# Latent projections as three float16 products of split weights and rows

## The edit

The weights of the latent projections and their rows are split into a float16 high and low part, and each product becomes three: high by high, high by low, low by high. Per tensor a bound is needed first: during the key projection the weights are read once more in 20 pieces of up to 1,024 columns, and ScalarE sums the absolute values of each row of a piece; the largest sum gives the scale. The weights themselves are loaded earlier (behind the loads for the output projection, and between and after the last broadcasts of key scales), and GpSimd scales and splits them in 19 pieces, three instructions a piece (one piece has four), in one chain. The jobs wait for the pieces instead of the loads. VectorE makes the low parts of the normalised rows and of the latents; the evictions apply the scale back. The eight ropes move to follow the odd jobs 9 to 23.

```diff
+XN_SCALE = 512.0
+QC_SCALE = 2.0 ** -17
...
+TENSORS = ("dq", "dkv", "kr", "qr", "uq", "uk", "uv")
+WIDTHS = dict(dq=4 * DCQ, dkv=4 * DCV, kr=4 * NH * DR, qr=3 * NH * DR, uk=NH * DH, uq=3 * NH * DH, uv=NH * DH)
+SPLIT_ORDER = ("dq", "dkv", "kr", "qr", "uk", "uq", "uv")
+WPIECE = 1024
+MOST_CHUNKS = 6
+BOUND_PIECES = [(name, c) for name in SPLIT_ORDER for c in range((WIDTHS[name] + WPIECE - 1) // WPIECE)]
+BOUND_IN = (0, 4, 1, 3, 3, 3, 3, 3)
...
+        def split_home(c):
+            home = o_ctx + 77824 if c == 0 else o_ctx + 4 * WPIECE * (c - 1)
+            return at(home, [2, WPIECE], F16)
...
+        def piece_parts(c):
+            out = []
+            for name in SPLIT_ORDER:
+                lo = max(mla_at[name], c * WPIECE)
+                hi = min(mla_at[name] + WIDTHS[name], (c + 1) * WPIECE)
+                if lo < hi:
+                    out.append((name, lo - mla_at[name], hi - mla_at[name], lo % WPIECE))
+            return out
...
-            r = n - (UQ0 - 1)
-            return r if 0 <= r < NROPE else None
+            r = (n - QR0 - 3) // 2
+            return r if n % 2 and 0 <= r < NROPE else None
...
+        need_w = {0: last_piece("dq"), 1: last_piece("dkv"), KR0: last_piece("kr"), QR0: last_piece("qr"),
+                  UK0: last_piece("uk"), UQ0: last_piece("uq", QC * WPIECE), UQ0 + 4: last_piece("uq"),
+                  V0: last_piece("uv")}
...
+            def load_bounds(j):
+                first = sum(BOUND_IN[:j])
+                for n in range(first, first + BOUND_IN[j]):
+                    name, c = BOUND_PIECES[n]
+                    if n >= 3:
+                        sp.wait_ge(wab, n - 2)
+                    else:
+                        sp.wait_ge(s_q, QT)
+                    hi = min(WIDTHS[name], (c + 1) * WPIECE)
+                    sp.dma_start(wbound[n % 3][:, 0:hi - c * WPIECE], flat[name][:, c * WPIECE:hi]).then_inc(
+                        ld_wb[n % 3], 16)
...
             for j in range(3, STEPS):
                 sp.wait_ge(xlo, ctx_extent(j - 3) + 1)
                 sp.dma_start(stage[j % 3], ctx[:, :, j * TOK:(j + 1) * TOK]).then_inc(ld_ctx[j], 16)
+                load_bounds(j - 2)
+            load_bounds(STEPS - 2)
+            load_bounds(STEPS - 1)
...
+                    if k == 0 and h == H - 2:
+                        fetch("kr", WPIECE, WIDTHS["kr"], ld_kr)
+                    elif k == 0 and h == H - 1:
+                        fetch("qr", 0, WIDTHS["qr"], ld_a["qr"])
...
+                    fetch("dq", 0, WIDTHS["dq"], ld_a["dq"])
+                    fetch("dkv", 0, WIDTHS["dkv"], ld_a["dkv"])
+                    fetch("kr", 0, WPIECE, ld_a["kr"])
+            fetch("uk", 0, WIDTHS["uk"], ld_a["uk"])
+            sp.wait_ge(vtr, NCH * G)
+            fetch("uq", 0, QC * WPIECE, ld_a["uq"])
+            fetch("uq", QC * WPIECE, WIDTHS["uq"], ld_uq)
+            fetch("uv", 0, WIDTHS["uv"], ld_a["uv"])
...
-            exchange(0, krT, turned_k, QR0 // 2)
+            exchange(0, krT, turned_k, QR0 // 2 - 1)
             sp.wait_ge(pj, QR0)
-            for k in (0, 1):
+            sp.dma_start(wg32[:, 0, :], wg[:, 0]).then_inc(ld_g[0], 16)
+            exchange(1, qrT, turned_q, UK0 // 2 - 1)
+            sp.wait_ge(pj, UK0)
+            for k in (1, 2):
                 sp.dma_start(wg32[:, k, :], wg[:, k]).then_inc(ld_g[k], 16)
-            exchange(1, qrT, turned_q, UK0 // 2)
-            sp.wait_ge(pj, UK0)
-            sp.dma_start(wg32[:, 2, :], wg[:, 2]).then_inc(ld_g[2], 16)
             sp.wait_ge(pj, UQ0)
...
+            def turn_bounds():
+                free(6)
+                pe.wait_ge(wst, W_MAX)
+                pe.transpose(ps[0:len(TENSORS), 6, 0:P], wmax[:, :], id32[:, :]).then_inc(wst, 1)
+            def spread_tops():
+                n = len(TENSORS)
+                pe.wait_ge(wst, W_TOP)
+                pe.matmul(ps[:, 6, P:P + n], wtop[0:n, 0:1].broadcast_to([n, P]), id32[0:n, 0:n], start=True,
+                          stop=True).then_inc(wst, 1)
+                read[6] = (wst, W_SCALE)
...
-            pe.wait_ge(s_xnTe, 2 * QT)
+            pe.wait_ge(xnlo, QT)
             for n, (dst, products) in enumerate(JOBS):
-                for name in need_w.get(n, []):
-                    pe.wait_ge(ld_a[name], 16)
+                if n in need_w:
+                    pe.wait_ge(wsp, split_steps(need_w[n]))
                 if n == QR0:
-                    pe.wait_ge(pja, 1)
-                    pe.wait_ge(pjd, 1)
+                    pe.wait_ge(qcl, KR0)
                 if n >= 6:
-                    pe.wait_ge(pjd if n % 2 else pja, (n - 6) // 2 + 1)
+                    pe.wait_ge(*job_stored(n - 6))
                 width = 512 // len(products)
                 for b, (lhs, rhs, kc) in enumerate(products):
                     for k in range(kc):
-                        last = pe.matmul(ps[:, n % 6, b * width:(b + 1) * width], lhs(k), rhs(k),
-                                         start=(k == 0), stop=(k == kc - 1))
+                        for i, (lpart, rpart) in enumerate(((0, 0), (0, 1), (1, 0))):
+                            last = pe.matmul(ps[:, n % 6, b * width:(b + 1) * width], lhs(k, lpart), rhs(k, rpart),
+                                             start=(k == 0 and i == 0), stop=(k == kc - 1 and i == 2))
                 last.then_inc(pj, 1)
...
+            def bound_max():
+                dve.wait_ge(wab, len(BOUND_PIECES))
+                dve.tensor_reduce(wmax[:, :], wabs[:, :, :], AX, ALU.max).then_inc(wst, 1)
+            def bound_top():
+                n = len(TENSORS)
+                dve.wait_ge(wst, W_TURNED)
+                dve.tensor_reduce(wtop[0:n, :], ps[0:n, 6, 0:P], AX, ALU.max).then_inc(wst, 1)
+            def weight_scales():
+                dve.wait_ge(wst, W_SPREAD)
+                link(dve.tensor_scalar(wunit[:, :], ps[:, 6, P:P + len(TENSORS)], TINY, 1.0 / F16_TOP, ALU.max, ALU.mult))
+                dve.reciprocal(wscale[:, :], wunit[:, :]).then_inc(wst, 1)
+            def weight_unscales():
+                both = 1.0 / (QC_SCALE * XN_SCALE)
+                dve.tensor_scalar(wun[:, 2:3], wunit[:, 2:3], 1.0 / XN_SCALE, None, ALU.mult)
+                dve.tensor_scalar(wun[:, 3:5], wunit[:, 3:5], wunit[:, 0:1], both, ALU.mult, ALU.mult)
+                dve.tensor_scalar(wun[:, 5:7], wunit[:, 5:7], wunit[:, 1:2], both, ALU.mult, ALU.mult).then_inc(wst, 1)
+            bound_max()
+            for i, (g, j) in enumerate(FIRST_V):
                 max_values(g, j)
+                if i == 2:
+                    bound_top()
+            weight_scales()
...
+            for t in range(QT):
+                dve.wait_ge(s_xnTe, QT + t + 1)
+                dve.scalar_tensor_tensor(xnT2[:, 1, :, t * P:(t + 1) * P],
+                                         ps[:, 4 + t, :].rearrange("p (k a) -> p k a", k=KC), XN_SCALE,
+                                         xnT2[:, 0, :, t * P:(t + 1) * P], ALU.mult, ALU.subtract).then_inc(xnlo, 1)
+            weight_unscales()
+            dve.wait_ge(wst, W_UNSCALE)
             for n in range(NJ):
                 dst, products = JOBS[n]
-                if n % 2:
+                if n < KR0:
+                    dve.wait_ge(qch, n + 1)
+                    dve.scalar_tensor_tensor(qccT[:, 1, 2 * dst:2 * dst + 2, :],
+                                             ps[:, n % 6, :].rearrange("p (a b) -> p a b", a=2), QC_SCALE,
+                                             qccT[:, 0, 2 * dst:2 * dst + 2, :], ALU.mult, ALU.subtract).then_inc(qcl, 1)
+                elif n % 2:
                     dve.wait_ge(pj, n + 1)
-                    if len(products) == 2:
-                        dve.tensor_copy(dst, ps[:, n % 6, :].rearrange("p (a b) -> p a b", a=2)).then_inc(pjd, 1)
-                    else:
-                        dve.tensor_copy(dst, ps[:, n % 6, :]).then_inc(pjd, 1)
-                if n == UQ0 - 1:
+                    src = ps[:, n % 6, :].rearrange("p (a b) -> p a b", a=2) if len(products) == 2 else ps[:, n % 6, :]
+                    dve.tensor_scalar(dst, src, unscale_of(n), None, ALU.mult).then_inc(pjd, 1)
+                if rope_after(n) == 0:
                     dve.wait_ge(ld_rope, 32)
                 if rope_after(n) is not None:
                     rope(rope_after(n))
...
+            def split_piece(c):
+                home = split_home(c)
+                if c:
+                    pool.wait_ge(wsp, split_steps(c))
+                else:
+                    pool.wait_ge(wst, W_SCALE)
+                    pool.wait_ge(vtr, NCH * G)
+                parts = piece_parts(c)
+                for name, lo, hi, col in parts:
+                    i = TENSORS.index(name)
+                    if lo == 0:
+                        pool.wait_ge(ld_a[name], 16)
+                    elif (name, lo) == ("kr", WPIECE):
+                        pool.wait_ge(ld_kr, 16)
```

(143 more changed lines are left out.)

## The computation

```python
x = x + xattn(layernorm(x), ctx, ...)          # 16 heads, int8-like rounding
def attn(x, ...):                              # x = layernorm(x), 256 x 512
    qc = x @ W_D_Q                             # 512 x 384
    q_base = qc @ W_U_Q                        # 384 x 2048
    q_rope = rope(qc @ W_Q_R)                  # 384 x 1024
    c = x @ W_D_KV                             # 512 x 128
    k_base = c @ W_U_K                         # 128 x 2048
    k_rope = rope(x @ W_K_R)                   # 512 x 1024
    v = c @ W_U_V                              # 128 x 2048
    ...                                        # 16 heads of softmax(q k) v, then @ W_O
x = x + attn(layernorm(x), ...)
x = x + ffn(layernorm(x), ...)                 # ternary weights
```

## The kernel as it stood

| | kernel before |
|---|---|
| measured, median of 3 | 580.66 us |
| profiled execution, its own time | 580.32 us |
| its span | 578.5 us |
| TensorE busy | 527.9 us (91%) |
| VectorE busy | 457.5 us (79%) |
| ScalarE busy | 364.8 us (63%) |
| GpSimd busy | 28.3 us (5%) |
| latent projections on TensorE | 375.6 to 443.4 us |
| first product of the latent attention | 444.2 us |
| loads of their weights issued | 344.7 to 349.8 us |
| loads of the output projection's weights and residual issued | 308.4 to 309.8 us |
| GpSimd's last work | 319.1 to 321.6 us |
| in 98 to 110 us (keys): VectorE, ScalarE busy | 11.28 of 12, 6.94 of 12 |

### Its profile

One profiled execution on the slowest core, in us unless ns is written; L12 is line 12 of the kernel. 1 busy time (PEld: TensorE's weight loads), 2 busy tenths in 40 slices (PEclk: granted clock), 3 DMA queues, 4 the chain that ended last, 5 costly groups with the idle time before them and its releaser, 6 DMA issues. The chain is left out here.

```text
span 578.5 us, 10652 instructions
## 1 busy us (share of the span) xinstructions
PE 527.9 (91%) x4286; PEld 334.5 (58%) x4286; DVE 457.5 (79%) x858; ACT 364.8 (63%) x431; POOL 28.3 (5%) x28
## 2 busy tenths in 40 slices
PE   3999999999899999999998798699999899996995
PEld 2444555553566666665665565488885666652572
DVE  2599999966899989998999798401494789878995
ACT  5624656464699989988998789500244754586342
POOL 0300000000300110020004200000000000000000
PEclk9999999999999999999998789889999999998999
DMA  8723300042345525553546459803957304300000
GB/s 317 270 74 90 129 1 1 0 134 85 130 146 166 167 107 181 159 182 106 183 148 231 165 170 400 346 1 71 289 220 292 158 1 158 133 1 1 1 2 36
DMA packets 20145, 78.84 MB, mean 136 GB/s; under 512 B 2176, under 2 KB 3200, under 8 KB 16896
## 3 DMA queue, kind: packets, MB, share of 16 engines
q1 hardware_dynamic: 20096, 78.16, 38.6%
HBM read 75.27 MB, written 0.79 MB: 131 GB/s over the span
## 5 line engine op out<-in xcount | busy, mean ns | idle before, releaser
L1123 DVE CUSTOM_DVE_ANT_0 arena<-ps,arena 128x1024 f32<-128x1024 f32 x128 | 152.5, 1220 | 16.2 <-issue 7.7
L1531 ACT ACTIVATE arena<-arena,small 128x4096 int16<-128x4096 f32 x32 | 121.6, 3799 | 2.5 <-DVE small L1136 2.4
L600 PE MATMUL ps<-arena 128*128 128x512 f16 x384 | 100.1, 380 | 0.0
L641 PE MATMUL ps<-small,arena 128*128 128x128 bf16 x1024 | 81.4, 224 | 8.3 <-DVE arena L1143 4.9
L566 PE MATMUL ps<-arena 128*128 128x512 f16 x384 | 85.2, 379 | 1.2 <-DVE arena L1054 1.2
L641 PEld LDWEIGHTS ps<-small,arena 128*128 128x128 bf16 x1024 | 60.8, 100 | 17.9 <-issue 6.9
L1538 ACT ACTIVATE arena<-ps 128x512 int32<-128x512 int32 x96 | 56.9, 593 | 20.0 <-PE ps L641 19.7
L815 PE MATMUL ps<-arena 128*128 128x256 f32 (+1 forms) x288 | 67.8, 399 | 0.7 <-ACT arena L1620 0.7
L815 PEld LDWEIGHTS ps<-arena 128*128 128x128 f32 x288 | 56.0, 195 | 12.0 <-issue 3.3
L566 PEld LDWEIGHTS ps<-arena 128*128 128x128 f16 x384 | 37.2, 98 | 43.6 <-issue 1.5
L657 PEld LDWEIGHTS ps<-arena 128*128 128x128 f16 x1024 | 42.9, 97 | 29.5 <-issue 7.3
(11 more groups left out here) (172 smaller groups left out, 725.1 us busy)
## 6 DMA issues: line engine op xcount, KB each, us to landing
arena<-key_scales SPq DMA_DIRECT2D x64, 512.0 KB, 5.1
arena<-in_ctxT SPq DMA_DIRECT2D x8, 1024.0 KB, 5.7
arena<-in_wg SPq DMA_DIRECT2D x4, 1024.0 KB, 8.7
arena<-in_wo SPq DMA_DIRECT2D x2, 2048.0 KB, 12.1
arena<-in_wu SPq DMA_DIRECT2D x4, 1024.0 KB, 6.7
arena<-in_wd SPq DMA_DIRECT2D x4, 1024.0 KB, 5.9
arena<-in_wuq SPq DMA_DIRECT2D x1, 3072.0 KB, 24.3
arena<-in_wkr SPq DMA_DIRECT2D x1, 2048.0 KB, 13.8
```

Source lines behind the costliest of these rows:

```text
L600: last = pe.matmul(ps[:, bank, :], wv16[wpart][:, k, g * P:(g + 1) * P], ctx16[cpart][:, k, tok], start=(k == 0 and i == 0), stop=(k == KC ...
L641: last = pe.transpose(ps[:, bank, :].bitcast(BF16)[:, b * P:(b + 1) * P], p16[u % 2][:, (8 * q + b) * P:(8 * q + b + 1) * P].bitcast(BF16) ...
L1123: dve.tensor_tensor_reduce(sc[:, u % 2, i * SCW:(i + 1) * SCW], ps[:, 2 * (n % 2):2 * (n % 2) + 2, :].rearrange("p a b -> p (a b)"), skb[: ...
L1531: act.activation(p16[u % 2], sc[:, u % 2, :], ACT.Exp, bias=ebias[:, u % 2:u % 2 + 1], scale=sq[:, i:i + 1], accum_out=rsum[:, u:u + 1]).t ...
```

## Timing with the edit

Run time stayed within half a per cent, down by 0.33%.

The changed kernel takes 578.56 us (median of 18 runs, 576.87 to 580.66), the kernel before 580.67 us in the same series. The ratio is 0.9967, 95% interval 0.9953 to 0.9981: about 2 us faster, where some 10 to 11 us were forecast. The profiled execution spans 577.8 us (before 578.5 us) and took 579.61 us, 1 us more than the median.

What follows compares the result with a forecast made beforehand. TensorE's latent products were taken as the limit: 17.2 us saved, less 2 us for slowed splitting, 2 us for bounds and scales and 3 us for loads and low rows, left about 10 to 11 us: 570 us, range 562 to 581 us.

Steps and rivals of the forecast that it cites:

- three float16 products for one in float32: Latent projections on TensorE: 67.8 us of float32 products become 50.6 us, taking 17.2 us off the path.
- the 50.6 us: Latent projections: three float16 products for each of 136 narrow and 8 wide ones, 45.3 + 5.3 us.
- VectorE just keeps up with the ropes: Latent jobs: eight eviction-and-rope pairs of 2.8 us from job 9, then five evictions, end near 427 us, as TensorE does.
- ScalarE has room for the 20 sums: Key projection: ScalarE's 20 sums for the bounds fit into its idle time there.
- the bounds cost little: End of the key projection: bounds and scales cost about 2 us against the gain.
- The pace of GpSimd: Weight splitting on GpSimd: about 5 us a piece, 95 us for 19 pieces.
- its start: GpSimd is free to split at 321.6 us, so the last piece is there at about 417 us.
- The rival in which the float16 copy costs 2.96 us: GpSimd splitting: pieces take 6.8 us, jobs end near 457 us, time about 594 us; chance of slower 0.12.
- 2 us for slower splitting: GpSimd splitting beside VectorE's ropes, which have two SBUF inputs: one-input passes may slow, charged 2 us.
- 3 us for the early weights and the low rows together: Between the key-scale broadcasts: 4.5 MB of weights, and the low rows, together cost 3 us.

## Looking back

### Why the prediction was wrong, step by step

**The main cause.** The float16 products do save what they should, and the splitting on GpSimd gives nearly all of it back in two ways that were priced too low: the early loads that it needs push back the cross attention, and its instructions hold up VectorE's rope steps and normalising passes, which work from SBUF (the on-chip memory) to SBUF. With nearly all splitting left out and the loads put back behind the key-scale broadcasts the kernel took 566.45 us against 580.07 us before, a gain of 13.6 us; with the splitting left out alone it took 574.33 us; with both in, 578.56 us against 580.67 us.

**The products were sized rightly.** The prediction put three float16 products for one in float32 at 17.2 us less on TensorE. Without the disturbances the stage from the first latent product to the latent attention took 53.05 us instead of 68.65 us, 15.6 us less. The missing 1.6 us lie mostly at its start: for about 3.8 us the granted clock was 0.50, which costs some 1.9 us; such a start is in the 67.8 us of the float32 products, while the 50.6 us were reckoned at full clock throughout. That VectorE just keeps up with the ropes was right as well: with GpSimd out of the way TensorE waited 0.3 us for the evictions behind them. That ScalarE has room for the 20 sums and that the bounds cost little was right too: 2 us were set, and the first scores came 0.65 us later (128.97 instead of 128.34 us).

**The pace of GpSimd was sized rightly, its start was not.** A piece was put at 5 us and takes 4.57 us. The start was put at 321.6 us, when GpSimd is free; it was 330.0 us. The first piece's high and low parts go where the values lie, so it waits for TensorE's last turn of the values, which the prediction overlooked; that turn ended at 323.8 us before and at 329.8 us after, because it stands behind the slot that waits for the broadcast. The first weights themselves had been issued at 310.9 us and landed within 8.4 us. The two errors cancel: the last piece was ready at 418.3 us (forecast 417 us), before the value jobs need it, and TensorE waited for no piece. The rival in which the float16 copy costs 2.96 us did not come: it takes 1.06 us.

**The step that failed most by the traces: contention was charged to the wrong engine.** The prediction saw one GpSimd pass of 2.96 us beside a VectorE instruction with two SBUF inputs and charged 2 us for slower splitting. It was VectorE that waited. Steps of the first two ropes took up to 2.50 us instead of 0.69 us, while GpSimd's passes beside them grew by only 0.3 to 0.4 us (1.04 to 1.35 us, 2.13 to 2.49 us). The evictions behind the ropes came late, TensorE stood idle for 4.45 us and then ran 3.5 us at a granted clock of 0.54. With the last two of 19 pieces not split, so that GpSimd was done before the first rope, the rope steps took 0.7 us, the waits fell to 0.3 us, the stage to 53.20 us from 58.87 us, and the kernel took 574.14 us. Before the stage the two normalising passes took 1.37 and 2.16 us instead of 0.55 us each; in the traces this costs 2.5 us in the chain, though the times did not resolve it. Together 8.2 us by the traces, where 2 us were set; by the medians leaving out the splitting gave 4.2 us (578.56 against 574.33 us).

The Trainium skill, "SBUF — State Buffer", section "SBUF: two separate sides", says that GpSimd and VectorE share a pair of ports as an exclusive lock, held for a whole instruction, which VectorE takes for instructions with two SBUF inputs, against a GpSimd instruction that reads SBUF, or in a 2-port mode. This case's trace agrees for the ropes: L1407, 0.69 us long when alone, came at 410.76 us during a GpSimd subtraction and ended at 413.26 us, 0.54 us after it. VectorE's evictions, which read PSUM, stayed at 0.75 us beside the same GpSimd work. The normalising pass has one tensor as input and was held up too; in which mode it ran no run here shows.

**The early loads were priced too low.** The prediction set 3 us for the early weights and the low rows together. The low rows cost 0.4 us. The loads put 1.5 MB more before the next broadcasts at a place where 1.75 MB for the output projection already stood, VectorE's wait for a broadcast grew from 0.9 to 5.4 us, and the attention ended about 4 us later than the 0.65 us of its later start explain (4.76 us in all). In the kernel before, the same early loads alone cost 6.4 us (586.47 against 580.07 us; 3.5 to 6.9 us by the interval). The prediction set its price without asking in which slot the queue was already full: in the kernel before the DMA share from 313 to 318 us was 0.97.

**A term that was not in the sum.** The stretch from the latent attention to the end grew from 134.3 to 135.6 us though no instruction in it was changed; about 1 us of it is a stretch at lower granted clock right at its start. The kernels with float16 products all have it, those with float32 products do not, so it came with the change.

The account by the profiles, in us, gain positive (53.20 us is from the kernel that leaves the last two pieces unsplit, 2.53 us from the one with nearly no splitting):

| | forecast | measured |
|---|---|---|
| jobs without disturbance, 68.65 to 53.20 | 17.2 | 15.45 |
| GpSimd beside VectorE, 2.53 + 5.67 | -2 | -8.20 |
| early loads, 4.76 - 0.65, and low rows, 0.43 | -3 | -4.54 |
| bounds and scales | -2 | -0.65 |
| behind the jobs | 0 | -1.34 |
| sum | 10.2 | 0.72 |

The spans differ by the same 0.7 us. The medians of the times differ by 2.1 us; single executions lie up to 3 us from the median for the kernel before and up to 4 us for the one with the early loads alone.

What stays open is how the cost divides between the two causes. Together it is 12.1 us by the medians (578.56 against 566.45 us) and 13.5 us by the spans (577.8 against 564.3 us). By the spans of one profiled execution each, the splitting costs 8.2 us (577.8 against 569.6 us) and the early loads 5.3 us (569.6 against 564.3 us). By the medians of the same kernels it is 4.2 us (578.56 against 574.33 us) and 7.9 us (574.33 against 566.45 us), the other way round. Either way both cost more than was set for them. The granted clock differs from execution to execution: with the early loads alone the two shorter ones (582.51 and 584.37 us) had a mean of 0.978 and 0.979, the three longer ones (586.47 to 587.15 us) 0.970 to 0.973, and the profiled execution without the splitting was the shortest of its four, at the highest clock. Why the clock differs between executions of one kernel was not pursued.

### What to carry to other kernels

When work moves to GpSimd, look at what VectorE does in the same stretch. Here its elementwise passes from SBUF to SBUF were held up until a GpSimd instruction had ended (0.69 us became up to 2.50 us), while its evictions from PSUM and its row statistics were not; if the path runs through VectorE, this is priced there, not on GpSimd. Before moving a large load earlier, ask whether the queue that it joins is already full at that place: here it joined one at a DMA share of 0.97 and cost 6.4 us by itself. Read the DMA share slot by slot, beside the wait that ends last there, and not as a mean. And take more than one execution of a kernel before dividing a cost between causes: here one trace each and the medians rank the two causes in opposite order.

### What was unexpected on the hardware

A VectorE rope step of 0.69 us took up to 2.50 us beside a GpSimd subtraction of 2.4 us, and GpSimd lost only 0.3 us: the two did not share, one waited for the other. The granted clock also differed behind the change: TensorE's idle gap of about 2 us at the start of the latent attention (2.02 us in both kernels) was followed by a granted clock of 1.00 in the kernel before, and of 0.66 to 0.68 for 5 us in the changed one, where the four records of the first value product (L973) took 1.70 us instead of 1.03 us. These are stretches partly at the lower of the clock's two levels, 1.2 instead of 2.4 GHz. Ahead of the gap TensorE did the same in both for 5.9 us, the first scores of the latent attention at a granted clock of 1.00; what differs is further ahead. Idle stretches among the jobs do not explain it: in all four kernels with float16 products, also where TensorE waited only 0.3 us during the jobs, the granted clock of the 5 us behind the gap was 0.66, and in both kernels with float32 products 1.00. Why it fell behind the float16 jobs was not settled. From the latent attention to the end it took 135.6 to 135.7 us in all four kernels with float16 products, with or without splitting, and 134.3 and 134.7 us in the two with float32.
